# Negated row maxima as three extra contraction rows of the self attention's score product

### What does this kernel compute?

```python
scores = jnp.einsum('bhqd,bhkd->bhqk', q, k) * scale
causal = jnp.tril(jnp.ones((seq_len, seq_len), dtype=bool))
scores = jnp.where(causal, scores, jnp.finfo(scores.dtype).min)
attn = jax.nn.softmax(scores, axis=-1)
out = jnp.einsum('bhqk,bhkd->bhqd', attn, v)
```

### What was edited?

The three bf16 parts of the 16 negated maxima of a half are now packed in 48 columns (`MP = 3`), and after the transpose and ScalarE's copy three transfers on SP's queue, of 16 x 512 bytes each, put them into rows 96 to 98 of `qstack`. Rows 96 to 98 of `kstack` are set once to 1.0. So the score product of `probs` has a contraction of 99 rows, and the product with `pick` is gone. `probs` of a half waits for the three transfers. SP's queue walks the list of steps, so that transfers and weight loads come in its order. The memset of `npart` and the table `pick` go. `AFTER` places some steps a few positions earlier or later.

```diff
+MP = 3
+AUG = STK + MP
+TWO_ONES = float(np.array([0x3F803F80], np.uint32).view(np.float32)[0])
...
 AFTER = {
-        "start": [9, 9, 9, 9, 9, 11, 14, 16, 16, 16],
-        "ahead0": [0, 1, 3, 5, 6, 6, 6, 6, 7, 8, 11, 12, 13, 15, 16, 16],
+        "start": [9, 9, 9, 9, 9, 11, 14, 14, 14, 14],
+        "ahead0": [0, 1, 3, 5, 6, 7, 7, 7, 7, 8, 11, 12, 13, 15, 16, 16],
...
-        "ahead1": [2, 4, 5, 7, 7, 7],
+        "ahead1": [1, 4, 5, 7, 7, 7],
...
-        npart = sb("npart", [P, 2, TB, STK], BF16)
-        npartT = sb("npartT", [STK, 2, SEQ], BF16)
+        npart = sb("npart", [P, 2, TB, MP * HALF], BF16)
+        npartT = sb("npartT", [MP * HALF, 2, SEQ], BF16)
...
+        def shift_in(eng, L, b, half):
+
+            eng.wait_ge(shift_landed[half], 16 * MP * (L * B + b + 1))
...
-            filled(sp, ("proj", 0, NT - 1))
-            w(wq1, chunks("wq1"), "wq1")
-
-            sp.wait_ge(ctx_quant, B * DC)
-            w(wk1, chunks("wk1"), "wk1")
-            w(wv1, chunks("wv1"), "wv1")
...
+            for st in steps:
+                if st[0] == "peakT":
+                    _, L, b, half = st
+
+                    released(sp, st)
+                    for q in range(MP):
+                        sp.dma_start(qstack[STK + q:STK + q + 1, half * HALF:(half + 1) * HALF, :],
+                                     npartT[q * HALF:(q + 1) * HALF, half, :]).then_inc(shift_landed[half], 16)
+                elif st == ("proj", 0, NT - 1):
+
+                    filled(sp, st)
+                    w(wq1, chunks("wq1"), "wq1")
+                elif st == ("ctxsum", B - 1):
+                    sp.wait_ge(ctx_quant, B * DC)
+                    w(wk1, chunks("wk1"), "wk1")
+                    w(wv1, chunks("wv1"), "wv1")
...
-            nc.gpsimd.memset(npart[:, :, :, :], 0.0).then_inc(cleared, 1)
...
+            V.memset(att[STK:AUG, 16 * KB:32 * KB], TWO_ONES).then_inc(kones_ready, 1)
...
                 elif k == "peakT":
+                    _, L, b, half = st
                     ps = filled(act, st)
-                    release(A.activation(npartT[:, st[3], :], ps[0:STK].bitcast(BF16)[:, 0:SEQ], ACT.Copy), st)
+                    if L or b:
+
+                        shift_in(act, *divmod(L * B + b - 1, B), half)
+                    release(A.activation(npartT[:, half, :], ps[0:MP * HALF].bitcast(BF16)[:, 0:SEQ], ACT.Copy), st)
...
                     if k == "probs" and g % NGH == 0:
-                        nm = ("peakT", L, b, g // NGH)
-                        released(pe, nm)
+                        if st == ("probs", 0, 0, 0):
+                            pe.wait_ge(kones_ready, 1)
+                        shift_in(pe, L, b, g // NGH)
...
-                                mm(ps[:, lo:lo + n], kstack[0:STK, kv, kt * P:(kt + 1) * P], qstack[0:STK, h, kt * P:SEQ],
+                                mm(ps[:, lo:lo + n], kstack[0:AUG, kv, kt * P:(kt + 1) * P], qstack[0:AUG, h, kt * P:SEQ],
                                    start=True, stop=False)
-                                mm(ps[:, lo:lo + n], pick[:, h:h + 1].to_broadcast([STK, P]), npartT[:, half, kt * P:SEQ],
-                                   start=False, stop=False)
                                 ins = mm(ps[:, lo:lo + P], identb[:, :], causalK[:, :], start=False, stop=True)
```

More of the change, by code:

```diff
@@ L74 @@
 AFTER = {
-        "start": [9, 9, 9, 9, 9, 11, 14, 16, 16, 16],
-        "ahead0": [0, 1, 3, 5, 6, 6, 6, 6, 7, 8, 11, 12, 13, 15, 16, 16],
-        "ctxq": [1, 3, 4, 7, 7, 18, 19, 19],
[9 rows of a table removed]
[L87 to L91, removed]
+        "start": [9, 9, 9, 9, 9, 11, 14, 14, 14, 14],
+        "ahead0": [0, 1, 3, 5, 6, 7, 7, 7, 7, 8, 11, 12, 13, 15, 16, 16],
+        "ctxq": [0, 0, 0, 0, 0, 17, 17, 18],
[9 rows of a table added]
+        "queries": [2, 4, 5, 28],
+        "queries0": [14, 35, 49, 68, 88, 96, 114],
+        "queries1": [84, 134, 138, 139, 151, 155, 161, 170, 175, 175, 179, 197, 206, 223, 234],
+        "outputs": [34, 54, 68, 84, 87, 89, 94, 108, 119, 140, 156, 158, 158, 160, 160, 166, 169, 170, 170, 171,
+        176, 183, 183, 184, 189, 194, 211, 230, 230, 233, 246, 262, 277, 282, 282, 282, 282, 282, 282, 282, 282, 282,
         282, 282, 282, 282, 282, 282],
@@ L412, in decoder_kernel @@
         identf = sb("identf", [P, P])
-        tables_f = att[:, 56 * KB:56 * KB + 3 * P + H]
-        tables = sb("tables", [P, 3 * P + H], BF16)
+        tables_f = att[:, 56 * KB:56 * KB + 3 * P]
+        tables = sb("tables", [P, 3 * P], BF16)
         identb, causalQ, causalK = (tables[:, i * P:(i + 1) * P] for i in range(3))
-        pick = tables[0:STK, 3 * P:3 * P + H]
         onesb = sb("onesb", [P, P], BF16)
@@ L453, in decoder_kernel @@
         cleared = sem("cleared")
+        kones_ready = sem("kones_ready")
         qs_ready = sem("qs_ready")
@@ L461, in decoder_kernel @@
         npart_ready = sem("npart_ready")
+        shift_landed = [sem(f"shift_landed{i}") for i in range(2)]
         x_ready = sem("x_ready")
@@ L583, in _ @@
                 w(wqkv0[:, c, :], chunks("wqkv0")[:, c, :], f"wqkv0{c}")
-            w(tables_f, io["tables"], "tables")
+            w(tables_f, io["tables"][:, 0:3 * P], "tables")
             for dst, name in ((rope, "rope"), (identf, "identf"), (emask, "emask")):
@@ L599, in _ @@
             w(bo1, row("bo1"), "bo1")
-            filled(sp, ("proj", 0, NT - 1))
-            w(wq1, chunks("wq1"), "wq1")
-            sp.wait_ge(ctx_quant, B * DC)
-            w(wk1, chunks("wk1"), "wk1")
-            w(wv1, chunks("wv1"), "wv1")
[L608 to L637, removed]
+            for st in steps:
[12 more added lines that the diff above has]
+                    w(wv1, chunks("wv1"), "wv1")
+                elif st == ("out", 0, NT - 1):
+                    filled(sp, st)
+                    w(wo1, chunks("wo1"), "wo1")
+                elif st == ("norm", 1, NT - 1):
+                    sp.wait_ge(x_ready, x_count(1, NT - 1))
+                    packed(wxk, chunks("wxk"), "wxk")
+                    w(wxv, chunks("wxv"), "wxk")
+                    w(wa1, chunks("wa1"), "wa1")
+                    w(wb1, io["wb1"], "wa1")
+                    w(rw[:, :, :], chunks("rw"), "route")
+                    w(rb[:, :], row("rb"), "route")
+                elif st == ("norm", 2, NT - 1):
+                    sp.wait_ge(x_ready, x_count(2, NT - 1))
+                    w(bf1, row("bf1"), "bf1")
+                elif st == ("proj", 1, NT - 1):
+                    filled(sp, st)
+                    w(ctxT, chunks("ctxT"), "ctxT")
+                    for i in range(2):
+                        for g in range(XKV):
+                            cols = slice(g * XG * XD, (g + 1) * XG * XD)
+                            packed(wxq[i][:, :, cols], chunks("wxq")[:, i * DC // 2:(i + 1) * DC // 2, cols], "wxq")
+                elif st == ("ctxV", B - 1, CTX // P - 1):
+                    filled(sp, st)
+                    filled(sp, ("out", 1, NT - 1))
+                    for g in range(XKV):
+                        n = slice(g * QC, (g + 1) * QC)
+                        lo = g * XG * XD
+                        w(wxo[0:XD, n, :], io["wxo"][lo:lo + QC * XD, :].rearrange("(c p) n -> p c n", p=XD), "wxo")
+                        w(wxo[XD:P, n, :], io["wxo"][lo + QC * XD:lo + XG * XD, :].rearrange("(c p) n -> p c n", p=TAIL),
+                          "wxo")
+                elif st == ("xq", NQ - 1):
+                    filled(sp, st)
+                    w(wf1, chunks("wf1"), "wf1")
@@ L772, in _ @@
                         if t == 0:
-                            dve.wait_ge(cleared, 3)
+                            dve.wait_ge(cleared, 2)
                         link(V.tensor_copy(vaug[:, t, 0:KV0, 0:HD],
@@ L823, in _ @@
                     released(dve, ("peak", L, b, half * NGH + NGH - 1))
-                    if L == 0 and b == 0:
-                        dve.wait_ge(cleared, 2)
-                    part = [npart[:, half, :, q * H + half * HALF:q * H + half * HALF + HALF] for q in range(3)]
+                    part = [npart[:, half, :, q * HALF:(q + 1) * HALF] for q in range(MP)]
                     m = nmax[:, half, :, :]
@@ L1356, in _ @@
                     for tl in range(TB):
-                        ins = nc.tensor.transpose(ps[0:STK, tl * P:(tl + 1) * P], npart[:, half, tl, :], identb[:, :])
+                        ins = nc.tensor.transpose(ps[0:MP * HALF, tl * P:(tl + 1) * P], npart[:, half, tl, :], identb[:, :])
                     give(ins, st)
```

### What did one profiled run look like?

How to read it: one execution, slowest core, us unless ns; L and a number is a source line. 1 busy time by engine, 2 the same in 40 slices (tenths; PEclk the granted TensorE clock), 3 DMA queues, 4 the chain that set the end, 5 groups by cost and what they waited for, 6 DMA issues and landing times.

```text
span 714.9 us, 11767 instructions
## 1 busy us (share of the span) xinstructions
PE 638.3 (89%) x4640; PEld 481.6 (67%) x4644; DVE 408.4 (57%) x780; ACT 335.8 (47%) x625; POOL 162.9 (23%) x130
## 2 busy tenths in 40 slices
PE   7768889789868998869799999899999999999995
PEld 3547766554466554558569888788778867778862
DVE  1675446642587424565360138766777887777623
ACT  1544542343344323523453446666666754566520
POOL 1007630040000220000010000444354433345411
PEclk9978999999999999989999999999999999999998
DMA  8810030000011301910000510100000000000000
GB/s 266 296 59 2 2 118 1 2 1 0 1 60 24 97 17 47 229 20 2 1 1 1 138 39 1 59 1 2 1 1 1 2 1 16 16 1 2 1 0 31
DMA packets 29943, 27.84 MB, mean 39 GB/s; under 512 B 18368, under 2 KB 20160, under 8 KB 29888
## 3 DMA queue, kind: packets, MB, share of 16 engines
q1 hardware_dynamic: 29888, 27.08, 12.9%
HBM read 26.03 MB, written 1.05 MB: 38 GB/s over the span
## 4 chain that ended last, share of the span: by engine, by line
PE 71%; DVE 15%; ACT 8%; issue 4%; DMA 1%; POOL 1%; SPq 0%; POOLq 0%; ACTq 0%; DVEq 0%
PE psum L1272 13%; PE psum L1544 5%; PE psum L1511 4%; PE psum L1278 4%; PE psum L1280 4%; PE psum L1279 4%; PE psum L1299 3%; PE psum L1346 3%; DVE nmax L819 3%; PE psum L1339 3%; PE psum L1529 3%; PE psum L1348 2%; PE psum L1500 2%; PE psum L1530 2%; PE psum L1501 2%
## 5 line engine op out<-in xcount | busy, mean ns | idle before, releaser
L685 POOL TENSOR_TENSOR att<-att,xrden 128x768 f32<-128x768 f32 x64 | 93.9, 1467 | 189.0 <-DVE xrden L978 189.0
L1092 ACT ACTIVATE att<-psum 128x1536 f32<-128x1536 f32 x32 | 46.4, 1449 | 72.0 <-PE psum L1350 72.0
L698 POOL TENSOR_TENSOR stats<-stats,powers 128x1 f32<-128x1 f32 x24 | 16.8, 702 | 261.1 <-DVE stats L717 261.1
L970 DVE TENSOR_REDUCE xnb<-psum 128x1 f32<-128x768 f32 x64 | 61.0, 954 | 22.9 <-PE psum L1502 22.7
L1346 PE MATMUL psum<-att 96*128 96x256 bf16 (+1 forms) x256 | 60.2, 252 | 5.3 <-ACT att L1092 4.4
L1233 ACT ACTIVATE att<-psum,xnb 128x768 f32<-128x768 f32 x64 | 57.8, 903 | 11.7 <-DVE xnb L970 11.6
L1348 PE MATMUL psum<-npartT,tables 96*128 96x256 bf16 (+1 forms) x256 | 58.2, 249 | 0.0
L1272 PE MATMUL psum<-wts,xT 128*128 128x512 f32 x128 | 56.7, 595 | 0.0
L1511 PE MATMUL psum<-identf,att 128*128 128x128 f32 x384 | 52.6, 273 | 4.3 <-DVE wxqlow_b L987 4.2
L1023 ACT ACTIVATE att<-tmp 128x1536 bf16<-128x1536 f32 (+1 forms) x16 | 20.3, 1267 | 66.7 <-DVE vaug L786 40.4
L1350 PE MATMUL psum<-tables 128*128 128x128 bf16 x256 | 51.3, 223 | 0.0
(11 more groups left out here) (212 smaller groups left out, 1585.8 us busy)
## 6 DMA issues: line engine op xcount, KB each, us to landing
wts<-in_wxq SPq DMA_DIRECT2D x16, 144.0 KB, 2.6
wts<-in_wxo SPq DMA_DIRECT2D x4, 576.0 KB, 8.1
wts<-in_ctx SPq DMA_DIRECT2D x1, 2048.0 KB, 10.1
wts<-in_wo SPq DMA_DIRECT2D x2, 1024.0 KB, 9.5
wts<-in_wf SPq DMA_DIRECT2D x2, 1024.0 KB, 10.3
wts<-in_ctxT SPq DMA_DIRECT2D x1, 2048.0 KB, 7.7
wts<-in_wqkv SPq DMA_DIRECT2D x4, 384.0 KB, 5.6
xT<-in_xT SPq DMA_DIRECT2D x4, 256.0 KB, 4.7
```

The source lines that it names most:

```text
L685: nc.gpsimd.tensor_tensor(v, v, xrden[:, u % 4:u % 4 + 1].to_broadcast([P, KEYS]), ALU.mult).then_inc(xnorm_ready, 1)
L970: V.tensor_reduce(xnb[:, u % 4:u % 4 + 1], ps[:, 0:KEYS], AX.X, ALU.max, negate=True).then_inc(xnb_ready, 1)
```

### How long did it take before?

| what | value |
|---|---|
| time, median of 3 (lowest to highest) | 716.86 us (713.69 to 717.71) |
| the profiled execution's own time | 716.64 us |
| its span | 714.9 us |
| mean granted TensorE clock | 0.976 of full |
| TensorE busy, 50 to 120 us | 61.70 of 70.00 us |
| TensorE busy, 300 to 355 us | 42.95 of 55.00 us |
| TensorE busy, 400 to 715 us (cross attention and after) | 297.5 of 315 us |

### Faster or slower?

Run time went down by 0.79%.

The changed kernel takes 709.84 us (median of 13 runs, 705.52 to 717.22), the kernel before 716.18 us in runs on the same chips (713.69 to 717.71). The ratio is 0.9921, with a 95% interval of 0.9894 to 0.9949: faster by 0.8%, some 6 us. The profiled execution of the changed kernel took 714.43 us; it is among the longer ones, and had the clock 0.955 where the median run has 0.96. One of the 13 runs, 717.22 us at clock 0.948, counts as a slow one and is left out of the ratio. Mean granted clocks in the other twelve go from 0.951 to 0.966; those of the kernel before from 0.972 to 0.981 in the 20 runs beside the experiments.

What follows compares the result with a forecast made beforehand. Until about 355 us TensorE's work in program order, broken by short waits, was taken to bound the kernel. From 716.9 us, 16 saved and 4 added for transfers gave 705 us, range 697 to 713.

Steps and rivals of the forecast that it cites:

- Everything after is cross attention and is left as it is.: After about 355 us: the stretch was taken as cross attention that the change does not touch.
- The removed products: Self attention: 256 selector products after score products removed, 21.8 us of TensorE's queue, 16 us of it kept at the end.
- near 3.2: Period in us of a four-head group with one peak and one probs, down from 3.75; 0.55 of 0.68 us saved.
- the two maxima: Reads of 0.69 and 1.14 us from the peaks' one PSUM region; with its 1.16 us filling, a 3.0 us loop.
- The transfers cost 2.2 us for a half, 4 us in all: Before each of eight halves' first probs: three small transfers, 2.2 us each half, partly hidden, charged 4 us in all.
- The three halves that I had named: The first half and those opening the second layer's batches, said to have little work to hide the transfers.
- A contraction of 99 rows costs nothing: Score products with 99 rows instead of 96: no added time, since a 128-row product starts its successor after 0.06 us.
- The fill of ones: At the kernel's start: claimed done while the first weights load, with no time charged.
- The way to a slower kernel that was named: Transfers wait behind weight loads, some 3 us bare in eight halves; half the saving lost: 733 us; slower's chance 0.06.

### Why was the prediction partly right?

The prediction was 705 us, and 697 to 713: the time, 709.84 us, lies inside, and "faster" was right. The reason given for it was not. The main cause of the measured gain is the new order of steps in the cross attention, where neither the removed products nor the transfers act. The kernel before with the four rows of the order table that weave this stage, and nothing else, took 710.7 us (ratio 0.9937 [0.9904, 0.9969]), and the changed kernel with the four rows put back took 713.9 us (0.9978 [0.9943, 1.0013]). The rest of the change is worth about 1.6 us, which can't be told from nothing. As 713.9 us lies just above the range, it was luck that the time came to lie in it: a gain that the sum did not have made up for terms that were off.

Step by step:

- "Everything after is cross attention and is left as it is." This failed, and outright. The products there are untouched, but the diff moves steps in four rows of the table for it, one of them by 24 places (`"queries"` goes from `[2, 4, 4, 4]` to `[2, 4, 5, 28]`), and the stretch from its first to its last score product shrank from 233.4 to 228.6 us. So the change reaches beyond the self attention, and "a few positions earlier or later" is too little said of it. The rows of the table stood in the diff, and I took them for the small adjustments that the new transfers needed.
- The removed products take 21.8 us of TensorE's queue, of which 16 us reach the end. This term was mis-sized: with a product of the same shape put back ahead of each score product, the changed kernel took 719.6 us instead of 709.8 us, so the removal brought 9.8 us. Without the transfers it brought 7.7 us (711.0 to 703.3 us). The queue itself did shrink: where the clock is full, a group of four heads with a peak step takes 3.84 us from its first mask product to the next group's in the kernel before, and 3.19 us in the changed one, against 3.75 and "near 3.2" foreseen. That is 0.65 us saved and not 0.55, and the two maxima, said to hold the period, kept TensorE waiting only once, for 0.8 us, between 82 and 98 us of the changed kernel. What the sum did not have is the clock. Its median was 0.970 with the products and 0.96 without. Over twelve runs of the changed kernel alone, a line through times and clocks falls by 6.0 us for 0.01 of clock, over thirteen of the kernel before by 5.9 us. By that line the clock took back about 6 us, which with the 9.8 us makes the 16 us, and about 5 us without the transfers, which makes 13 us. This is an estimate and no more: filling the pauses raised the clock by 0.012 and brought 1.8 us, where the line says 7.
- The transfers cost 2.2 us for a half, 4 us in all. From copy to product it takes 3.5 us: ScalarE's copy, two issues at 0.5 to 0.6 us each, and 1.84 us from the third issue to its landing. TensorE stood idle for them in five of eight halves, 9.2 us. With the same transfers sent to unread rows and no wait for them the kernel took 703.3 us, so the waits cost 6.5 us; with the products kept they cost 8.6 us (711.0 to 719.6 us). The term was mis-sized, by 2.5 to 4.6 us. The three halves that I had named, the first and those that open the second layer's batches, did lie bare; the last half of each layer came on top.
- A contraction of 99 rows costs nothing: this held, 0.11 us and 0.06 us from start to start as before. The fill of ones is done while the first weights load: it ran from 1.6 to 5.1 us, so it held too.
- The clock was not in the sum at all, though the profile of the kernel before already showed it under full speed there (7, 8 and 8 tenths in slices 3, 4 and 18). The Trainium skill's page "TensorE: Matmul & The Clock Gate" (Part 1, "What's actually happening") says that a monitor sets the gate by how busy TensorE has been. The traces agree: filling the pauses with products whose result is thrown away raised the median clock from 0.96 to 0.972.

Four kernels, all with the new order, one for each combination of products and waits:

| | no wait for transfers | wait for transfers |
|---|---|---|
| products kept | 711.0 us, clock 0.976 | 719.6 us, clock 0.970 |
| products gone | 703.3 us, clock 0.967 | 709.8 us, clock 0.96 |

("Products kept, no wait" has ScalarE's copy as before and no transfers; "products gone, no wait" has the transfers running unread.) Each step down saves 7.7 or 9.8 us, each step right costs 6.5 or 8.6 us, and each takes 0.006 to 0.01 off the clock. The diagonal from 711.0 to 709.8 us is what the idea of the change brings. How much of the clock's fall belongs to the pauses at each place, and how much to the missing products, is not settled beyond this table. Nor was it separated which of the moved steps in the cross attention bring the 4.8 us; TensorE's waits for VectorE there fell by 3.5 us.

The way to a slower kernel that was named, with 3 us bare in all eight halves, did not come about: five halves lay bare, for 9.2 / 5 = 1.8 us each.

### What carries over to other kernels?

A diff that re-weaves an order table changes the time wherever that table reaches: time the table alone first, on the old kernel, or the credit goes to the wrong edit. Less work on TensorE can give back less than its share of the queue where the stretch around it already has pauses: here some 16 us, by estimate, became 9.8 us while the granted clock fell by 0.01. Read the PEclk row before counting the gain. A chain through small transfers is priced from the producer's last write: here the copy, two issues on the queue, then the landing of the last, 3.5 us, and it has to be hidden at each place, not on average.

### What was not expected of the hardware?

- A transfer of 8 KB inside the chip's buffers, 16 pieces of 512 bytes, took 1.8 us (1.8 to 2.9) from issue to landing, hardly less than the 2.1 us of a 256 KB store; the queue spent 0.59 us (median) on each issue, once 1.61 us. The Trainium skill's page "DMA: Bandwidth & Descriptors" (section "Anatomy of one DMA", written for GpSimd's transfers) has a fixed cost of about 2.0 us whatever the size; these transfers, issued by the sync engine, come near it with 1.8 us.
- Two kernels whose counts of products differ by 6% (4388 and 4640 recorded) ran at mean granted clocks 0.016 apart, and the spread from run to run is wider in the one with fewer: 0.951 to 0.966 in twelve runs against 0.972 to 0.981 in twenty, which is 705.5 to 715.1 us against 713.6 to 720.6 us. It need not come from the count: with the products put back and the transfers kept, ten runs went from 0.964 to 0.976.
